# A DLRM tower with a two-layer interaction network: a new order of the products, and 31 instead of 32 slabs of sums

## The edit

The 127 products of two fields of the same group stand in another order (`RUNS`, 15 runs in place of 12), so that blocks of 32 rows have no weight in more slabs. The cross sums of the fields C+3 to C+5 move there: one half into rows 32 to 63 of the slabs of X to X+2, the other into rows 64 to 95 of those of Y to Y+2 (`SPARE_AT`); those of C+6 to C+9 stay in rows 96 to 127 of eight slabs. Those of the three fields C to C+2 are left for two slabs of their own (`XYC_AT`), the second of them half full. So there are 31 slabs. `copy_rows0` makes six copies of an octet in place of four; `z_sums` has 31 products in place of 32, and waits for these copies ahead of its eleventh product, where it was the seventeenth. VectorE forms the products of a tile with three more instructions. At the start the folded weights take more copies on ScalarE and VectorE, and six of the slabs get two products of their own on TensorE instead of being part of a wide one.

```diff
@@ -67,33 +67,36 @@
 C_ONE = XYR + F
-def pair_runs(start, kinds):
-
-    runs, c = [], start
-    for kind in kinds:
-        for first, apart, dims in kind:
-            runs.append((c, first, first + apart, dims))
-            c += math.prod(n for n, _, _ in dims)
-    return runs, c
-
-
-SQUARES = ((X, 0, ((F - X, 1, 1),)), (C, 0, ((X, 1, 1),)))
-NEIGHBOURS = ((X, 1, (((F - X) // 2, 2, 2),)), (C, 1, ((X // 2, 2, 2),)))
-THIRDS = ((X, 2, ((4, 4, 4), (2, 1, 0))), (C, 2, ((2, 4, 4), (2, 1, 0))))
-FOURTHS = ((X, 3, ((4, 4, 4), (2, 1, 0))), (C, 3, ((2, 4, 4), (2, 1, 0))))
-OCTS = tuple((lo, 4, ((4, 1, 0), (4, 0, 1))) for lo in (X, Y, C))
-LAST2 = ((C, 8, ((8, 1, 0), (2, 0, 1))),)
+LO1 = C_ONE
+BLOCK_X, BLOCK_C, HALF = LO1 + 32, LO1 + 96, 16
+
+
+RUNS = ((LO1 + 1, X, X, ((2, 3, 8, 8), (3, 1, 1, 1))),
+        (LO1 + 7, X, X + 1, ((2, 1, 8, 8),)),
+        (LO1 + 9, C, C, ((10, 1, 1, 1),)),
+        (LO1 + 19, C, C + 1, ((5, 1, 2, 2),)),
+        (LO1 + 24, C, C + 2, ((2, 2, 4, 4), (2, 1, 1, 0))),
+        (LO1 + 28, C, C + 3, ((2, 2, 4, 4), (2, 1, 1, 0))),
+        (BLOCK_X, X, X + 2, ((4, HALF, 4, 4), (2, 1, 1, 0))),
+        (BLOCK_X + 2, X, X + 3, ((4, HALF, 4, 4), (2, 1, 1, 0))),
+        (BLOCK_X + 4, X, X + 4, ((4, 8, 1, 0), (4, 1, 0, 1))),
+        (BLOCK_X + 36, Y, Y + 4, ((4, 8, 1, 0), (4, 1, 0, 1))),
+        (BLOCK_X + 8, X + 4, X + 4, ((2, 32, 8, 8), (4, 1, 1, 1))),
+        (BLOCK_X + 24, X + 3, X + 3, ((2, 32, 8, 8),)),
+        (BLOCK_X + 25, X + 2, X + 3, ((2, 32, 8, 8), (3, 1, 2, 2))),
+        (BLOCK_C, C, C + 4, ((4, 4, 1, 0), (4, 1, 0, 1))),
+        (BLOCK_C + 16, C, C + 8, ((8, 2, 1, 0), (2, 1, 0, 1))))
+NQ = LO1 + 128
 assert (C, X, Y, F) == (0, 10, 18, 26)
-RUNS, NQ = pair_runs(C_ONE + 1, (SQUARES, NEIGHBOURS, THIRDS, FOURTHS, OCTS, LAST2))
 def run_pairs(c, l, m, dims):
-    for i in itertools.product(*(range(n) for n, _, _ in dims)):
-        yield c, l + sum(a * d[1] for a, d in zip(i, dims)), m + sum(a * d[2] for a, d in zip(i, dims))
-        c += 1
-
-
-LO1, HI1 = C_ONE, NQ
+    for i in itertools.product(*(range(d[0]) for d in dims)):
+        yield tuple(at + sum(a * d[k] for a, d in zip(i, dims)) for k, at in ((1, c), (2, l), (3, m)))
+
+
+assert sorted(c for run in RUNS for c, _, _ in run_pairs(*run)) == list(range(LO1 + 1, NQ))
+HI1 = NQ
 R0, R1 = XYR + NF, HI1 - LO1
 N0 = 1 + X
 N1 = 1 + F
...
@@ -109,14 +112,15 @@
-XH = 3
-SPLIT, SPARE = XYR // 2, 3 * P // 4
-SPARED = X - 2 * XH
-assert 2 * SPARED == 8
+QUAD = 32
+SPLIT = XYR // 2
+SPARE_AT = ((1, X, 0, 3, 3), (2, Y, 1, 3, 3), (3, C, 0, 6, 4), (3, C + 4, 1, 6, 4))
+XYC_AT = ((0, 0, 0, 2), (0, XYR, 2, 1))
+C_SPARE = 8
 NG = (P - XYR) // NF
 GRAM_END = (X - 2 * NG) * NF
 S_XY, S_XYC = 0, 1
-S_G = S_XYC + XH
+S_G = S_XYC + 2
 S_1 = S_G + 1
 NS = S_1 + N1
 assert 2 * XYR == P and (X - NG) * NF <= P
...
@@ -336,11 +346,16 @@
         GRAM_MOVES = NG + X - 2 * NG
         HALVES = 2 * OCT
-        SLABS = [*range(S_1 + 1 + X, NS), *range(S_1 + 1, S_1 + 1 + X), *range(S_XYC, S_G), S_1, S_XY, S_G]
+        SLABS = [S_1 + 1 + j for lo, hi in ((X + 3, Y), (Y + 3, F), (X, X + 3), (Y, Y + 3), (C, X)) for j in range(lo, hi)]
+        FIRST_SPARE = S_1 + 1 + X
+        SLABS += [*range(S_XYC, S_G), S_1, S_XY, S_G]
+        QUADS_OF = [list(range(S_1 + 1 + j, S_1 + 5 + j)) for j in (X + 4, Y + 4, X, Y, C, C + 4)]
+        QUADS_OF += [[S_1 + 9, S_1 + 10, S_XYC, S_XYC + 1], [S_1, S_XY, S_G]]
+        assert sorted(sum(QUADS_OF, [])) == sorted(SLABS) == list(range(NS))
         Z2_SLABS = NS - 3
-        QUADS = -(-NS // 4)
+        QUADS = len(QUADS_OF)
         W_BANKS = (2, 3, 4, 5, 0, 1)
-        V_AHEAD = range(len(W_BANKS))
+        V_AHEAD = (0, 1, 4, 5)
         V_DVE = (4, 5)
         V_ACT = [i for i in range(QUADS) if i not in V_DVE]
         COLS = (slice(0, P), slice(P, BLK))
...
@@ -353,38 +368,37 @@
         def pair_columns(slab, at, dims):
-            ks = tuple(d[0] for d in dims)
-            return strided(slab, at, [[math.prod(ks[i + 1:]), k] for i, k in enumerate(ks)])
+            return strided(slab, at, [[cs, n] for n, cs, _, _ in dims])
         def term_runs(copy, role, slabs, runs):
             for c, l, m, dims in runs:
-                a, r, steps = ((l, m, [(n, sl, sm) for n, sl, sm in dims]), (m, l, [(n, sm, sl) for n, sl, sm in dims]))[role]
-                j0 = 2 * SPARED if c - LO1 >= SPARE else 0
-                ks = tuple(d[0] for d in dims)
+                a, r, steps = ((l, m, [(n, sl, sm) for n, _, sl, sm in dims]),
+                               (m, l, [(n, sm, sl) for n, _, sl, sm in dims]))[role]
+                j0 = C_SPARE if c >= BLOCK_C else 0
                 to = strided(slabs, j0 * slabs.ap[1][0] + c - LO1,
-                             [*([math.prod(ks[i + 1:]), k] for i, k in enumerate(ks)), [slabs.ap[1][0], F - j0]])
+                             [*([cs, n] for n, cs, _, _ in dims), [slabs.ap[1][0], F - j0]])
                 term = strided(V1, v1_row(a, r) + j0,
                                [*([sa * v1_step(a) + sr * F, n] for n, sa, sr in steps), [1, F - j0]])
                 ins = copy(to, term)
             return ins
-        def term_xy(copy, role, slabs, j0, j1, x0, x1, at):
-
-            to = strided(slabs, at, [[slabs.ap[1][0], j1 - j0], [F - Y, x1 - x0], [1, F - Y]])
+        def term_xy(copy, role, slabs, c, n, x0, x1, at):
+
+            to = strided(slabs, at, [[slabs.ap[1][0], n], [F - Y, x1 - x0], [1, F - Y]])
             if role == 0:
-                term = strided(V1, v1_rest(x0, Y) + j0, [[1, j1 - j0], [V1_XY, x1 - x0], [X, F - Y]])
+                term = strided(V1, v1_rest(x0, Y) + c, [[1, n], [V1_XY, x1 - x0], [X, F - Y]])
             else:
-                term = strided(V1, v1_rest(Y, x0) + j0, [[1, j1 - j0], [X, x1 - x0], [V1_XY, F - Y]])
+                term = strided(V1, v1_rest(Y, x0) + c, [[1, n], [X, x1 - x0], [V1_XY, F - Y]])
             return copy(to, term)
         def term_xys(copy, role, xyc, js):
-            for h in range(2):
-                term_xy(copy, role, xyc, h * XH, (h + 1) * XH, X, Y, h * XYR)
-            for h in range(2):
-                ins = term_xy(copy, role, js[:, h * SPARED:(h + 1) * SPARED], 2 * XH, X, X + 4 * h, X + 4 * h + 4, SPARE)
+            for k, at, c, n in XYC_AT:
+                term_xy(copy, role, xyc[:, k:k + n], c, n, X, Y, at)
+            for q, j, h, c, n in SPARE_AT:
+                ins = term_xy(copy, role, js[:, j:j + n], c, n, X + 4 * h, X + 4 * h + 4, q * QUAD)
             return ins
         RUNS_XY = [run for run in RUNS if run[1] >= X]
...
@@ -544,29 +558,37 @@
             def quad(i):
                 return [(s, bank[:, W_BANKS[i % len(W_BANKS)], n * H:(n + 1) * H])
-                        for n, s in enumerate(SLABS[4 * i:4 * i + 4])]
+                        for n, s in enumerate(QUADS_OF[i])]
             def own_terms(i):
                 v1_copied(pe, F - len(W_BANKS) + i)
-                j = SLABS[4 * i] - S_1 - 1
-                spare = j < 2 * SPARED
-                pe.matmul(bank[:, W_BANKS[i], 0:4 * H], own[:, 0, :] if spare else SP[:, S_1, :], w2_sb[:, j:j + 4, :],
+                j = QUADS_OF[i][0] - S_1 - 1
+                pe.matmul(bank[:, W_BANKS[i], 0:4 * H], own[:, 2, :] if j < X else SP[:, S_1, :], w2_sb[:, j:j + 4, :],
                           start=True, stop=False)
-                if spare:
-                    pe.matmul(bank[:, W_BANKS[i], 0:4 * H], own[:, 1 + j // SPARED, :], w2_sb[:, 2 * XH:X, :],
+                if j < X:
+                    pe.matmul(bank[:, W_BANKS[i], 0:4 * H], own[:, 5 + j // 4, :], w2_sb[:, 6:X, :],
                               start=False, stop=False)
             def turned_terms(i):
                 ahead = i in V_AHEAD
                 for n, (s, to) in enumerate(quad(i)):
-                    if not ahead and s > S_1:
-                        pe.matmul(to, SP[:, S_1, :], w2_sb[:, s - S_1 - 1, :], start=True, stop=False)
-                    elif S_XYC <= s < S_G:
-                        pe.matmul(to, own[:, 3, :], w2_sb[:, s - S_XYC, :], start=True, stop=False)
-                        pe.matmul(to, own[:, 4, :], w2_sb[:, s - S_XYC + XH, :], start=False, stop=False)
+                    j = s - S_1 - 1
+                    if not ahead and X <= j < X + 3:
+                        pe.matmul(to, own[:, 0, :], w2_sb[:, j, :], start=True, stop=False)
+                        pe.matmul(to, own[:, 3, :], w2_sb[:, 3 + j - X, :], start=False, stop=False)
+                    elif not ahead and Y <= j < Y + 3:
+                        pe.matmul(to, own[:, 1, :], w2_sb[:, j, :], start=True, stop=False)
+                        pe.matmul(to, own[:, 4, :], w2_sb[:, 3 + j - Y, :], start=False, stop=False)
+                    elif not ahead and j >= 0:
+                        pe.matmul(to, SP[:, S_1, :], w2_sb[:, j, :], start=True, stop=False)
+                    elif s == S_XYC:
```

(74 more changed lines are left out.)

## What the kernel has to compute

```python
e = jnp.stack([tbl_0[ids[:, 0]], ..., tbl_25[ids[:, 25]]], axis=1)        # (2048, 26, 32)
def _cin_layer(x_prev, x0, W, b):                                           # H1 = H2 = 128
    return jnp.einsum('bik,bjk,hij->bhk', x_prev, x0, W) + b[None, :, None]
x1 = _cin_layer(e, e, W1, b1)
x2 = _cin_layer(x1, e, W2, b2)
z = jnp.sum(jnp.concatenate([x1, x2], axis=1), axis=-1)                     # (2048, 256)
h = jnp.concatenate([z, dense_ctx], axis=1)
h = jnp.maximum(h @ W_top1 + b_top1, 0.0)
h = jnp.maximum(h @ W_top2 + b_top2, 0.0)
y = h @ W_top3
```

## Baseline

| | before |
|---|---|
| median of 3 runs | 468.77 us (468.41 to 469.72) |
| the profiled execution: its time, its span | 467.3 us, 465.5 us |
| PE (TensorE products) | 449.9 us busy, 97% of the span |
| PEld (TensorE weight loads) | 430.8 us, 93% |
| DVE (VectorE) | 319.8 us, 69% |
| POOL (GpSimd, the gathers) | 316.8 us, 68% |
| ACT (ScalarE) | 306.9 us, 66% |

### Profiler output for the unedited kernel

One profiled execution on the slowest core, in us unless ns is written; L12 is line 12 of the kernel. 1 busy time (PEld: TensorE's weight loads), 2 busy tenths in 40 slices (PEclk: granted clock), 3 DMA queues, 4 the chain that ended last, 5 costly groups with the idle time before them and its releaser, 6 DMA issues.

```text
span 465.5 us, 11498 instructions
## 1 busy us (share of the span) xinstructions
PE 449.9 (97%) x4496; PEld 430.8 (93%) x4496; DVE 319.8 (69%) x438; ACT 306.9 (66%) x797; POOL 316.8 (68%) x330
## 2 busy tenths in 40 slices
PE   5997999979999999999999999999999999999997
PEld 4877999969999999999999999999999999999996
DVE  4559979594959496877969495949688695946000
ACT  4679477657667675858576666768585766677552
POOL 5777777777777777777777777777777777770000
PEclk9999799989999999999999999999999999999999
DMA  9831021201212020201111020202010121000000
GB/s 208 222 81 30 13 56 15 56 13 18 51 16 56 13 54 14 54 14 30 38 19 47 13 55 13 54 13 54 13 51 16 21 47 16 17 14 11 1 9 0
DMA packets 27223, 17.85 MB, mean 38 GB/s; under 512 B 11497, under 2 KB 24896, under 8 KB 27200
## 3 DMA queue, kind: packets, MB, share of 16 engines
q1 hardware_dynamic: 14544, 11.97, 9.5%
q0 software_dynamic: 10432, 5.36, 8.1%
q10 hardware_dynamic: 2224, 0.21, 0.4%
HBM read 15.71 MB, written 0.01 MB: 34 GB/s over the span
## 4 chain that ended last, share of the span: by engine, by line
PE 78%; POOL 13%; issue 4%; DVE 2%; DMA 1%; ACT 1%; ACTq 0%; POOLq 0%
PE bank L599 22%; PE bank L630 22%; PE bank L585 13%; POOL embedding_sb L513 13%; PE bank L613 7%; PE bank L658 6%; PE bank L648 3%; PE bank L649 3%; PE bank L666 1%; PE bank L650 1%; DMA idx_all_sb<-ids 1%; DVE products_sb L1017 1%; DVE products_sb L1010 0%; DMA embedding_sb<-tbl,idx_all_sb 0%; ACT blockdiag_sb L843 0%
## 5 line engine op out<-in xcount | busy, mean ns | idle before, releaser
L513 POOL DMA_INDIRECT embedding_sb<-tbl,idx_all_sb x326 | 316.6, 971 | 102.6 <-issue 99.0
L630 PE MATMUL bank<-sums_sb,shared_sb 128*128 128x128 f32 x1024 | 118.2, 276 | 0.0
L630 PEld LDWEIGHTS bank<-sums_sb,shared_sb 128*128 128x128 f32 x1024 | 115.6, 192 | 2.6 <-issue 2.6
L970 DVE TENSOR_TENSOR one_hot_sb<-lookup_ids_sb,bank 125x2048 bf16<-125x2048 int32 (+1 forms) x30 | 115.2, 3880 | 0.0
L828 ACT ACTIVATE sums_sb<-bank 128x432 f32<-128x432 f32 x128 | 67.9, 530 | 52.1 <-PE bank L599 50.0
L599 PE MATMUL bank<-blockdiag_sb,products_sb 128*128 128x108 f32 x512 | 67.5, 287 | 0.0
L599 PE MATMUL bank<-blockdiag_sb,shared_sb 128*128 128x108 f32 x512 | 64.5, 279 | 0.0
L599 PEld LDWEIGHTS bank<-blockdiag_sb,products_sb 128*128 128x128 f32 x512 | 62.7, 200 | 0.0
L599 PEld LDWEIGHTS bank<-blockdiag_sb,shared_sb 128*128 128x128 f32 x512 | 59.7, 192 | 0.0
L1002 DVE STREAM_TRANSPOSE shared_sb<-embedding_sb 128x256 f32<-128x256 f32 (+1 forms) x24 | 17.0, 708 | 49.8 <-DMA embedding_sb<-tbl,idx_all_sb 48.9
L585 PEld LDWEIGHTS bank<-blockdiag_sb,products_sb 128*80 128x80 f32 x512 | 41.8, 157 | 8.7 <-issue 7.1
(11 more groups left out here) (92 smaller groups left out, 487.7 us busy)
## 6 DMA issues: line engine op xcount, KB each, us to landing
lookup_ids_sb<-ids_lookup SPq DMA_DIRECT2D x15, 384.0 KB, 3.6
embedding_sb<-tbl,idx_all_sb POOLq DMA_INDIRECT x326, 2.4
w_top_sb<-w_top_in SPq DMA_DIRECT2D x2, 512.0 KB, 7.9
sums_sb<-gram_sb SPq DMA_DIRECT2D x64, 16.0 KB
sums_sb<-w2t SPq DMA_DIRECT2D x1, 640.0 KB
blockdiag_sb<-tbl SPq DMA_DIRECT2D x4, 156.2 KB
sums_sb<-w2t SPq DMA_DIRECT2D x1, 512.0 KB, 7.3
sums_sb<-gram_sb SPq DMA_DIRECT2D x32, 8.0 KB
```

Of the source, the lines that this page charges most:

```text
L513: pool.indirect_dma_start(out=E[u][:, f * K:(f + 1) * K], out_offset=None, in_=tables[f], in_offset=bass.IndirectOffsetOnAxis(ap=idx_all[: ...
L630: mm = pe.matmul(z, V[rows, s, :], T[rows, s, COLS[u]], start=n in (0, Z2_SLABS), stop=n in (Z2_SLABS - 1, NS - 1))
L970: dve.tensor_tensor(one_hot[:, c:c + m * n, :].rearrange("p (f c) b -> p f c b", f=m), ids_sb[u][0:LR, i:i + m, :].unsqueeze(2).broadcast_ ...
```

## Measured

The kernel needs nearly the same time, 0.5% more.

| | before | after |
|---|---|---|
| median, 22 runs each | 469.52 us (466.75 to 471.5) | 471.59 us (468.91 to 473.35) |
| ratio, 95% interval | | 1.005 (1.0036 to 1.0065) |
| span of the profiled execution | 465.5 us | 470.5 us |
| PE busy, weight loads (PEld) busy | 449.9, 430.8 us | 454.1, 431.5 us |
| ACT, DVE, POOL busy | 306.9, 319.8, 316.8 us | 331.5, 326.1, 315.3 us |

The account below looks back on a forecast made before the run. The prediction took TensorE to set the time from the third tile on, gathers a second limit. Saving 3.15 us of products less 0.5 us of VectorE, 2.6 us, gave 466.2 us, range 465.1 to 468.3.

Parts of the forecast that it names:

- one slab less is worth 16 x 0.225 us: Fold on TensorE: 0.225 us saved a tile, 3.6 us in all, of which 14 tiles count: 3.15 us.
- The slower outcome that the prediction allowed for: Preparation 6 us longer, VectorE's 1.2 us a tile holding the gathers' chain: about 470.3 us; chance of slower 0.09.
- Only the folds from the third tile on count: First two tiles' gain only lengthens PE's second wait for block diagonals, 3.1 us ahead of the third; 14 tiles count.
- ScalarE's extra copies: Two more copies an octet on ScalarE, at most 0.54 us, made while TensorE works and needed only after ten slabs.
- VectorE's three extra instructions: On the path ahead of the third tile: at most 1.2 us a tile, by estimate nearer 0.5 us.
- The longer preparation: Before the first tile: about eleven more small TensorE products, estimated 2.5 us; the second wait hides about 3.1 us.
- The second limit: Gathers and VectorE ahead of the last tile: last gather issued at 419.66 regardless; no more than about 3 us saved.

## Review

### Why the prediction was wrong

**The main cause of the measured outcome.** The fold of a tile takes one product on TensorE for each slab of sums. The change takes one of them out of each of 16 tiles and leaves a slab that is only half full, which is folded over 64 rows amid products over 128. TensorE loses about 0.19 us at each change between these two heights, 0.39 us for going to 64 rows and back; that is more than the 0.22 us of the product saved. The fold went from 7.21 to 7.38 us. With that one slab folded over all 128 rows (half of its weights zero) and the rest of the change kept, the fold took 6.99 us and the kernel 466.16 us, 0.5% faster than before (468.32 us); with nothing but a 64-row slab put into the kernel before (which leaves out the cross sums of one field), its fold took 7.60 us and the kernel 474.89 us. From the third tile on 14 folds, 0.17 us longer each, make 2.4 us; the medians differ by 2.1.

**The mechanism.** The weight loads normally start every 0.112 us, while the one before still runs. At the change of height the next load starts 0.31 us after the one before, so the overlap is lost once. Two short slabs side by side cost as much as one (7.60 us), two with a product over 128 rows between them cost twice as much (7.99 us). The Trainium skill, page "TensorEngine Tiling (Array Packing)", section "Key Properties", says: "Mode switching requires drain: Changing tiling mode (not just tile) drains the TensorE". The trace is in line with this, with 0.31 us for 0.112 at each change; it doesn't show which tiling mode a product runs in, so that the pause is this drain is argued and not shown.

**The step that failed: one slab less is worth 16 x 0.225 us** (of which 14 tiles, 3.15 us, were counted). The prediction priced the fold by the number of its slabs, 7.21 us over 32, and passed over the other half of the same line of code, which gives one of the 31 slabs a height of its own. The term came out with the opposite sign: + 0.17 us a tile for - 0.225. At full height it is 7.21 - 6.99 = 0.22 us a tile, as priced. The slower outcome that the prediction allowed for (about 470.3 us) isn't what happened either: it asked for a preparation 6 us longer and 1.2 us more of VectorE a tile, where the first tile started 0.9 us later and VectorE took 0.3 us more.

**A hint stood in the profile before.** In every second tile the fold stands behind a product whose weights have one column (the last dense layer, L666), in the others behind products whose weights have 128 (L613). The chain of before:

```profile
394.05 2.38 PE bank L613 x56
396.43 0.52 PE bank L666 x2
396.95 7.34 PE bank L630 x64
...
420.05 2.38 PE bank L613 x56
422.44 7.21 PE bank L630 x64
```

Two passes of L666 take 0.52 us of the chain, while two passes over as many samples (256) with weights 128 wide take 0.43 to 0.45 in the dense layers (L649, L648), and the fold behind L666 takes 7.34 us for 7.21. So a product of another shape seems to delay itself and what follows; no run varies this one. Not every other height does: the dense layers' product over 96 rows (L650) takes 0.11 us in the chain, and the lookups over 125 rows run with no gap. But these two are bf16, and in f32 no height but 64 and 128 was measured.

**Steps that held, and how well.** The forecast was a saving of 2.6 us: 3.15 us of products less 0.5 us of VectorE, from 468.77 to 466.2 us. The changed kernel with that slab at full height took 466.16 us where the kernel before took 468.32, which is 2.2 us less (interval 1.3 to 3.6). So the size is right within the spread; that the two times agree to 0.04 us is luck, as the forecast started from 468.77 us and not from 468.32.

- Only the folds from the third tile on count, as the first two end in a wait for gathers: that wait is still there (two waits for the block diagonals, 6.7 us before, 6.8 after, 7.3 at full height). From the end of the third tile to the start of the last, 12 tiles took 302.80 us at full height for 305.48 before: 0.22 each.
- ScalarE's extra copies cost nothing: six copies of an octet took 0.23 + 0.19 + 1.04 = 1.46 us for 1.04 before, and no wait of PE for them appears.
- VectorE's three extra instructions took 0.3 us a tile (nine in 3.17 us for six in 2.87), nearer the 0.5 estimated than the bound of 1.2.
- The longer preparation moved the first tile by less than the 2.5 us estimated: from 47.49 to 48.35 us after, 49.10 at full height. How much of that the preparation made isn't shown, since with the preparation of before and nothing but heights changed the first tile started at 47.75, 48.09 and 50.15 us.
- The second limit: the prediction held that the gathers and VectorE ahead of the last tile let no more than about 3 us come out. In the profile of the changed kernel at full height that limit was reached. VectorE and ScalarE ahead of its last tile:

```profile
418.15 0.67 DVE L1024 STREAM_TRANSPOSE shared_sb<-embedding_sb 128x256 f32<-128x256 f32 x1 [6.10 <-DMA embedding_sb<-tbl,idx_all_sb]
...
421.52 3.17 DVE L1038 TENSOR_TENSOR shared_sb<-shared_sb,bank 128x192 f32<-128x192 f32 x9
...
426.37 1.99 ACT L865 ACTIVATE blockdiag_sb<-shared_sb 32x320 f32<-32x320 f32 x4 [1.72 <-DVE shared_sb L1024]
```

ScalarE waited 1.72 us for VectorE and had the block diagonals ready at 428.36 us; TensorE began the tile at 428.47. A shorter fold would gain next to nothing in this execution. But the limit isn't where the prediction put it. It took the last gather's time as fixed, and that gather was issued from 418.72 us on before, from 417.49 after and from 420.77 here; and it ended the path at VectorE, where TensorE waits for the block diagonals that ScalarE makes behind it. In the profile after, VectorE waited 5.7 us for TensorE ahead of the last tile, and the limit didn't bind.

**What differs between the profiles and the medians.** The spans of the two profiled executions, before and after, differ by 5.0 us: the third tile starts 1.1 us later (98.01 for 96.95; its gathers landed 0.75 us later), lasts 1.8 us longer, nearly all of it ahead of its fold, at a lower granted clock (0.90 for 0.95 between 90 and 125 us), and the 12 tiles behind it take 1.95 us more, 0.16 each. The last term is the fold's, while the medians differ by 2.1 us. How much of the first two belongs to the change and how much to single executions wasn't separated. In three kernels with nothing but heights changed the third tile started at 97.41, 98.11 and 98.84 us, with a granted clock of 1.00, 0.95 and 0.90 between 90 and 125 us, so differences of that size come without the change too.

### What to carry to other kernels

A product taken off TensorE is worth its interval only if those left keep their shape, as here where 0.22 us was saved and 0.39 lost. Before a half-filled block is cut to 64 rows, compare the interval of such a product with that of its neighbours in the trace; if it is longer, pad the block with zero weights to full height, or put all short products side by side so that the shape changes twice and not at each (two side by side cost 0.39 us, two apart 0.78). And in a chain with two limits (here TensorE and the gathers), work out the second one, with every engine on its path, before a further saving is planned.

### What the runs showed of the hardware that was not expected

- A product over 64 rows put in among products over 128 makes a stream of f32 products longer: 0.39 us for the pair of changes, whether one slab or two stand between them. It showed in every fold of the four kernels that have it, with 0.306 to 0.313 us between two weight loads in place of 0.112.
- By itself the lower height changes nothing in the pace: four weight loads over 64 rows took 0.52 us, as did four over 128. The Trainium skill, page "TensorE: Matmul & The Clock Gate", section "Why this matters for your kernels", says that a single product over 32 rows takes the same time as one over 128; for 64 rows the pace of the weight loads agrees, as long as the height stays the same.
- The change of height shows as idle time of the weight loads (1.2 us ahead of 20 of them), and as a longer mean of the product (323 ns), not as a wait for another engine; the list of waits doesn't have it.
